# One sequence at a time through the MLP of a transformer layer

### What is the reference?

```python
B, S, HIDDEN, NQ, NKV, HD, INTER = 16, 128, 256, 8, 1, 32, 1024    # float32 throughout

def ada_rms(x, t, w, tw):
    n = x * jax.lax.rsqrt(jnp.mean(jnp.square(x), axis=-1, keepdims=True) + EPS)
    return n * (w * (1.0 + t @ tw.T))[:, None, :]

h = ada_rms(x, time_emb, ln1_w, ln1_tw)
q, k, v = h @ Wq.T, h @ Wk.T, h @ Wv.T          # 8 query heads, 1 key and value head of 32
q, k = apply_rope(q, pos_ids), apply_rope(k, pos_ids)
attn = softmax(q @ k.T / sqrt(HD))              # 128 x 128 for each head, no mask
x = x + (attn @ v) @ Wo.T
h = ada_rms(x, time_emb, ln2_w, ln2_tw)
return x + (jax.nn.silu(h @ Wg.T) * (h @ Wu.T)) @ Wd.T
```

### What was edited?

The MLP takes one sequence at a time. A gate or up product moves 128 columns; two j blocks share a bank half, a sequence's eight j blocks make two halves q in place of four steps of a pair, and the banks of halves and of the down product alternate with the sequence. The number of elementwise operations a sequence and their sizes stay. The bounds of the MLP weights are found in two rounds (gate and up, then down). The scaling of the weights in place goes; high and low halves are made from the unscaled weights with the scale as an operand, all low halves on VectorE instead of GpSimd. All five streams have new orders.

The core of the diff (of the new orders only TensorE's around the loop and at the end, and VectorE's loop; of these the added lines and what they stand among):

```diff
@@ -221,11 +222,23 @@
 
         def c_bank(t):
 
-            return mlp_bank[0] if isinstance(t, int) and t < 2 else bank_a[:]
+            return mlp_bank[0] if t == 0 else bank_a[:]
 
         def x2_bank(t):
 
-            return mlp_ps[:, 2 if second(t) else 3, 0]
+            return mlp_ps[:, 1 if t == 0 else 2 * ((t + 1) % 2) + 1, 0]
+
+        def gate_banks(t, q):
+
+            return 2 * ((t + q) % 2)
+
+        def down_bank(t):
+
+            return mlp_ps[:, 2 * (t % 2), 0]
+
+        def m_quarter(m, t, q):
+
+            return m[:, t % 2, HH * q:HH * q + HH].rearrange("p j t -> p (j t)").rearrange("p (k u) -> p k u", u=TOK)
 
         def head_bank(t, i):
 
...
-            def low_of_pair(m, q):
-                wait(pool, m_hi_done, NPAIR * m + q + 1)
-                nc.gpsimd.tensor_tensor(m_lo[:, 2 * q:2 * q + 2], act_m[q % 2], m_hi[:, 2 * q:2 * q + 2],
+            def low_of_half(t, q):
+                wait(pool, m_hi_done, 2 * t + q + 1)
+                nc.gpsimd.tensor_tensor(m_quarter(m_lo, t, q), act_m[q], m_quarter(m_hi, t, q),
                                         ALU.subtract).then_inc(m_lo_done, 1)
-
-            def weight_low(pieces):
-                for i in pieces:
-                    wide, hi, lo = mlp_w[i]
-                    if i in W_VECTOR:
-                        pool.wait_ge(w_hi_dve, i + 1)
-                    else:
-                        pool.wait_ge(w_hi_act, i + 1 - W_SCALAR[0])
-                    nc.gpsimd.tensor_tensor(lo, wide, hi, ALU.subtract).then_inc(w_lo_pool, 1)
 
...
-            def weight_high(pieces):
-                for i in pieces:
-                    wide, hi, lo = mlp_w[i]
-                    act.wait_ge(w_scaled, i + 1)
-                    nc.scalar.activation(hi, wide, ACT.Copy).then_inc(w_hi_act, 1)
-
-            def tanh_of_pair(m, q):
-                wait(act, gu_mm, NPAIR * m + q + 1)
-                wait(act, gate_done, NPAIR * m + q)
-                k = 2 * (q % 2)
-                if isinstance(m, int) and m == 0 and q == 0:
+            def weight_high(i):
+                wide, hi, lo = mlp_w[i]
+                n = 0 if i < len(halves) else 1
+                act.wait_ge(*((ld_wgu[i // 4], 16) if n == 0 else (ld_wd, 16)))
+                act.wait_ge(mlp_scale_done, n + 1)
+                nc.scalar.activation(hi, wide, ACT.Copy, scale=mlp_scale[:, n + 1:n + 2]).then_inc(w_hi_act, 1)
+
+            def tanh_of_half(t, q):
+                wait(act, gu_mm, 2 * t + q + 1)
+                wait(act, gate_done, 2 * t + q)
+                k = gate_banks(t, q)
+                if t == 0 and q == 0:
                     act.wait_ge(gate_scale_done, 1)
                 nc.scalar.activation(th, mlp_ps[:, k:k + 2, 0], ACT.Tanh, scale=gate_scale[:]).then_inc(tanh_done, 1)
 
-            def high_of_pair(m, q):
-                wait(act, m_done, NPAIR * m + q + 1)
-                wait(act, down_mm, 2 * m)
-                nc.scalar.activation(m_hi[:, 2 * q:2 * q + 2], act_m[q % 2], ACT.Copy).then_inc(m_hi_done, 1)
+            def high_of_half(t, q):
+                wait(act, m_done, 2 * t + q + 1)
+                wait(act, down_mm, t - 1)
+                nc.scalar.activation(m_quarter(m_hi, t, q), act_m[q], ACT.Copy).then_inc(m_hi_done, 1)
 
...
-            def turn_x2(t, s, pairs):
+            def turn_x2(t):
+                s = t % 2
                 wait(pe, x2n_done, t + 1)
-                if isinstance(t, int) and t < 2:
-                    wait(pe, ctx_done, 4)
-                if pairs is not None:
-                    wait(pe, m_done, pairs)
+                wait(pe, m_done, 2 * t - 1)
                 for c in range(C):
                     mm = nc.tensor.transpose(x2_bank(t)[:, c * S:(c + 1) * S], x2n[:, s, c * P:(c + 1) * P], ident_sb[:])
                 mm.then_inc(x2_turned, 1)
 
-            def mlp_piece(m, i, turned):
-
-                if i < 2 * J:
-                    j, which = divmod(i, 2)
-                    q = j // 2
-                    if i in (0, J) and isinstance(m, int) and m == 0:
-                        pe.wait_ge(w_lo_pool, 4 if i == 0 else 8)
-                    if i == 0:
-                        wait(pe, h2_lo_done, 2 * m + 2)
-                        wait(pe, y_done, 2 * m - 1)
-                    elif i == 2:
-                        wait(pe, y_done, 2 * m)
-                    elif i % 4 == 0:
-                        wait(pe, m_done, NPAIR * m + q - 1)
-                    if i == 14 and turned:
-                        wait(pe, h2_lo_done, 2 * m + 3)
-                    ps = mlp_ps[:, 2 * (q % 2) + j % 2, which].rearrange("p (b t) -> p b t", t=S)
+            def gate_piece(t, j):
+
+                q, k = divmod(j, HH)
+                if t == 0 and k == 0:
+                    pe.wait_ge(w_lo, 4 * q + 4)
+                if j == 0:
+                    wait(pe, h2_lo_done, t + 1)
+                    wait(pe, m_done, 2 * t)
+                elif j == HH:
+                    wait(pe, y_done, t)
+                    wait(pe, ctx_done, 4)
+                for which in range(2):
+                    ps = mlp_ps[:, gate_banks(t, q) + k // 2, which, k % 2 * S:(k % 2 + 1) * S]
                     for c in range(C):
                         cols = slice(j * P, (j + 1) * P)
                         mm = three_passes(ps, wgu_hi[:, c, which, cols], wgu_lo[:, c, which, cols],
-                                          h2_hi[:, bass.ds(2 * m, 2), c], h2_lo[:, bass.ds(2 * m, 2), c], c == 0, c == C - 1)
-                    if i % 4 == 3:
-                        mm.then_inc(gu_mm, 1)
-                else:
-
-                    s, k = ((0, 0), (0, 1), (1, 0), (0, 2), (1, 1), (1, 2), (0, 3), (1, 3))[i - 2 * J]
-                    if s == 0 and isinstance(m, int) and m == 0:
-                        pe.wait_ge(w_lo_pool, 9 + k)
-                    if s == 0 and k == 0:
-                        wait(pe, m_done, NPAIR * m + 3)
-                    if s == 0 and k == 3 and not turned:
-                        wait(pe, last_m_lo, 1)
-                    elif s == 0:
-                        wait(pe, m_lo_done, NPAIR * m + k + 1)
-                    for j in (2 * k, 2 * k + 1):
-                        tokens = slice(s * S, (s + 1) * S)
-                        mm = three_passes(mlp_ps[:, s, 0], m_hi[:, j, tokens], m_lo[:, j, tokens],
-                                          wd_hi[:, j], wd_lo[:, j], j == 0, j == J - 1)
-                    if k == 3:
-                        mm.then_inc(down_mm, 1)
+                                          h2_hi[:, t, c], h2_lo[:, t, c], c == 0, c == C - 1)
+                if k == HH - 1:
+                    mm.then_inc(gu_mm, 1)
+
+            def down_piece(t, k):
+
+                if t == 0:
+                    pe.wait_ge(w_lo, 9 + k)
+                if k == 0:
+                    wait(pe, m_done, 2 * t + 1)
+                if t == LAST and k == 2:
+                    wait(pe, last_m_lo, 1)
+                elif t < LAST or k < 2:
+                    wait(pe, m_lo_done, 2 * t + k // 2 + 1)
+                for j in (2 * k, 2 * k + 1):
+                    mm = three_passes(down_bank(t), m_hi[:, t % 2, j], m_lo[:, t % 2, j], wd_hi[:, j], wd_lo[:, j], j == 0, j == J - 1)
+                if k == 3:
+                    mm.then_inc(down_mm, 1)
 
...
+            project_out(1)
+            project_qkv(3)
+            gate_piece(0, 0)
+            gate_piece(0, 1)
+            gate_piece(0, 2)
+            gate_piece(0, 3)
+            gate_piece(0, 4)
+            gate_piece(0, 5)
             turn_probs(2, 0)
+            gate_piece(0, 6)
             turn_probs(2, 1)
+            gate_piece(0, 7)
+            turn_x2(1)
             context(2, 0)
+            down_piece(0, 0)
             context(2, 1)
             turn_qk(3)
+            down_piece(0, 1)
+            for n in range(1, STEADY):
+                gate_piece(n, 0)
+                gate_piece(n, 1)
+                turn_context(n + 1)
+                scores(n + 2)
+                gate_piece(n, 2)
+                gate_piece(n, 3)
+                project_out(n + 1)
+                down_piece(n - 1, 2)
+                down_piece(n - 1, 3)
+                turn_probs(n + 2, 0)
+                project_qkv(n + 3)
+                gate_piece(n, 4)
+                turn_probs(n + 2, 1)
+                turn_x2(n + 1)
+                gate_piece(n, 5)
+                gate_piece(n, 6)
+                gate_piece(n, 7)
+                context(n + 2, 0)
+                context(n + 2, 1)
+                down_piece(n, 0)
+                down_piece(n, 1)
+                turn_qk(n + 3)
...
+            gate_piece(15, 0)
+            gate_piece(15, 1)
+            gate_piece(15, 2)
+            down_piece(14, 2)
+            down_piece(14, 3)
+            gate_piece(15, 3)
+            gate_piece(15, 4)
+            gate_piece(15, 5)
+            gate_piece(15, 6)
```

(190 more changed lines are left out.)

763 lines of the change are left out of this document (262 added, 501 removed).

### What did one profiled run look like?

The page is one execution under the profiler, slowest core; times in us unless marked ns, Lnnn a source line. Parts: engine busy times, 40 slices in busy tenths (PEclk is TensorE's granted clock), DMA queues, the critical chain, the costliest instruction groups (busy, mean ns, idle before and its releaser), DMA issues.

```text
span 240.0 us, 6514 instructions
## 1 busy us (share of the span) xinstructions
PE 226.7 (94%) x2305; PEld 194.2 (81%) x2305; DVE 186.4 (78%) x492; ACT 172.9 (72%) x471; POOL 113.2 (47%) x210
## 2 busy tenths in 40 slices
PE   7999778699899999999999999999999999999995
PEld 4888556487687888988888888888888888988884
DVE  5488998788877898779877887798879878786253
ACT  3978656979686879778777878697959693953341
POOL 0236664595954267325752566236632672045140
PEclk9999997999999999999999999999999999999999
DMA  6995442000001000000001000100010001000101
GB/s 191 290 410 189 123 143 89 1 3 1 4 0 46 0 3 3 29 20 0 3 0 46 0 7 0 46 0 3 0 48 1 3 0 45 1 3 0 46 1 45
DMA packets 6416, 11.06 MB, mean 46 GB/s; under 512 B 1136, under 2 KB 2032, under 8 KB 6256
## 3 DMA queue, kind: packets, MB, share of 16 engines
q1 hardware_dynamic: 5952, 10.32, 12.4%
q10 hardware_dynamic: 432, 0.34, 0.5%
HBM read 8.55 MB, written 2.10 MB: 44 GB/s over the span
## 4 chain that ended last, share of the span: by engine, by line
PE 64%; ACT 8%; DVE 7%; issue 4%; POOL 1%; POOLq 0%; DVEq 0%; ACTq 0%
PE mlp_ps L746 15%; PE mlp_ps L747 14%; PE mlp_ps L748 14%; ACT probs L501 4%; PE half_ps L846 4%; PE half_ps L855 4%; PE mlp_ps L891 2%; PE half_ps L837 2%; DVE raw_max L1191 2%; DVE rope_s L1170 1%; PE bank_b L820 1%; PE bank_a L867 1%; ACT cT_hi L514 1%; PE bank_b L746 1%; PE bank_b L748 1%
## 5 line engine op out<-in xcount | busy, mean ns | idle before, releaser
L746 PE MATMUL mlp_ps<-h_hi,wgu_hi 128*128 128x256 f16 x256 | 69.9, 273 | 1.2 <-issue 0.6
L748 PE MATMUL mlp_ps<-h_hi,wgu_lo 128*128 128x256 f16 x256 | 69.8, 273 | 0.0
L747 PE MATMUL mlp_ps<-h_lo,wgu_hi 128*128 128x256 f16 x256 | 69.8, 273 | 0.0
L501 ACT ACTIVATE probs<-half_ps,minus_max,unscale 128x128 f32<-128x128 f32 x120 | 44.6, 468 | 5.6 <-DVE minus_max L1194 5.6
L352 POOL TENSOR_TENSOR m_lo<-wgu_sb,m_hi 128x512 f16<-128x512 f32 x31 | 36.0, 1163 | 23.2 <-ACT m_hi L550 23.2
L746 PE MATMUL mlp_ps<-wd_hi,m_hi 128*128 128x256 f16 x128 | 35.0, 274 | 0.0
L748 PE MATMUL mlp_ps<-wd_hi,m_lo 128*128 128x256 f16 x128 | 34.9, 273 | 0.0
L747 PE MATMUL mlp_ps<-wd_lo,m_hi 128*128 128x256 f16 x128 | 34.9, 273 | 0.0
L545 ACT ACTIVATE wgu_sb<-mlp_ps,gate_scale 128x512 f32<-128x512 f32 x32 | 21.9, 685 | 12.2 <-PE mlp_ps L748 12.2
L746 PEld LDWEIGHTS mlp_ps<-h_hi,wgu_hi 128*128 128x128 f16 x256 | 25.0, 98 | 5.6 <-issue 1.3
L1312 DVE SCALAR_TENSOR_TENSOR wgu_sb<-wgu_sb,mlp_ps 128x512 f32<-128x512 f32 x32 | 21.8, 683 | 8.0 <-ACT wgu_sb L545 7.9
(11 more groups left out here) (176 smaller groups left out, 558.8 us busy)
## 6 DMA issues: line engine op xcount, KB each, us to landing
wgu_sb<-in_wgu_dram SPq DMA_DIRECT2D x2, 1024.0 KB, 7.6
xT_sb<-in_xT_dram SPq DMA_DIRECT2D x7, 256.0 KB, 3.0
x_sb<-in_x_dram SPq DMA_DIRECT2D x7, 256.0 KB, 3.3
out_dram<-x_sb SPq DMA_DIRECT2D x7, 256.0 KB, 2.0
wd_sb<-in_wd_dram SPq DMA_DIRECT2D x1, 1024.0 KB, 10.6
tw_sb<-in_tw_dram SPq DMA_DIRECT2D x2, 256.0 KB, 3.7
wqkv_sb<-in_wqkv_dram ACTq DMA_DIRECT2D x1, 320.0 KB, 3.9
x_sb<-in_x_dram SPq DMA_DIRECT2D x2, 128.0 KB, 3.3
```

The costliest lines, as they stand in the source:

```text
L501: e = nc.scalar.activation(probs[:, h], head_bank(t, i)[:, (h % HH) * S:(h % HH + 1) * S], ACT.Exp, bias=minus_max[:, h:h + 1], scale=unsc ...
L746: nc.tensor.matmul(out_ap, a_hi, b_hi, start=first, stop=False)
L747: nc.tensor.matmul(out_ap, a_hi, b_lo, start=False, stop=False)
L748: return nc.tensor.matmul(out_ap, a_lo, b_hi, start=False, stop=last)
```

### How fast was the old version?

| | |
|---|---|
| time, median of 3 runs (lowest to highest) | 242.89 us (241.85 to 244.44) |
| time of the profiled execution | 241.78 us |
| its span in the trace | 240.0 us |
| TensorE matmul (PE) busy | 226.7 us, 94% |
| VectorE (DVE) busy | 186.4 us, 78% |
| ScalarE (ACT) busy | 172.9 us, 72% |
| GpSimd (POOL) busy | 113.2 us, 47% |
| chain that ended last, share of PE | 64% |
| mean granted clock of TensorE | 0.993 of full speed |
| one 512-element operation of the MLP on 128 partitions: tanh (ACT), each product (DVE), high half (ACT), low half (POOL) | 0.685, 0.683, 0.636, 1.163 us |

### What happened to the run time?

The edit cost 2.4% of the run time.

The changed kernel takes 247.88 us (median of 4 runs, 245.99 to 249.26) where the kernel before took 242.37 us beside it: a ratio of 1.0244, 95% interval 1.0137 to 1.0352. Run once more, unaltered, it took 247.0 us, a ratio of 1.0189 (1.0111 to 1.0267). So it is slower, by some 5 us. Ratios and their intervals are formed from fast executions alone, so they can differ by about half a per cent from the quotient of the two medians beside them.

The account below looks back on a forecast made before the run. From the first MLP matmul to the end TensorE was taken to bound the kernel. The sum was 242.9 + 4.6 (width) + 2 (drain) + 1 (loop) - 5 (start) = 245.5 us, range 239.5 to 250 us.

Parts of the forecast that it names:

- the narrower products: Gate and up products as 1536 matmuls of 128 columns, not 768 of 256: 88.3 us after 83.7, 4.6 us more.
- the drain: Behind the last gate products: about 3.5 us of elementwise operations, covered by two down pieces instead of six; 2 us more.
- The loop: Gate products waiting for the product of the sequence just before: bank waits add 1 to 2 us, 1 in the sum.
- The start: Before 48 us: MLP starts with one sequence done instead of two, turning TensorE's idle and filler time into work; 5 us less.
- way to the other side: Start 9 us earlier, VectorE freeing the first sequence sooner, loop staying full: 239.5 us; chance of over 1% faster 0.27.

### Why the prediction held, and which of its terms did not

The forecast was 245.5 us, slower, as the sum of four terms on a TensorE that is full from the first MLP matmul on. The time, 247.88 us (247.0 when run again), has its sign and lies in its range; three of the terms were mis-sized. That the sum came out as near as it did is in part luck: the narrower products were put 2.6 us too high and the drain 2.9 us too low, and the two errors stand against each other.

**Main cause: the drain.** The drain is the end of the pipeline, where the attention runs out. The kernel is slower mainly because in its last four sequences TensorE waits for the chain tanh, product, product, high half, low half of a single sequence with too few matmuls to run meanwhile. TensorE's idle time after 198 us, without the 2.7 us behind the last matmul, is 0.1 us before and 5.0 us after. With these operations shortened to 8 of 512 elements for sequences 12 to 15, the changed kernel took 241.9 us instead of 247.0; the same shortening in the kernel before brought nothing (244.1 us beside 242.3). The forecast named the mechanism but gave it 2 us, where it was 4.9. It looked at the last sequence only, and for that it was right: two waits, 1.44 and 0.70 us. But the same wait for a low half came at sequences 12, 13 and 14 as well (0.54, 0.72 and 0.88 us), and shorter waits for other operands make up the rest, 0.6 us. As the attention runs out (its last scores are made at 209.74 us, its last context product at 219.10) there is ever less to cover a chain: the pair had six down pieces (3.9 us) that needed nothing of the last step, one sequence has two (1.3 us). That cover is the lever was shown by moving 1.3 us of down products behind the last gate product, with a bank of the finished attention: the waits fell from 4.3 to 3.0 us. All of that came at the last sequence; whether another order would cover the waits of sequences 12 to 14 no run has tried.

**The width of the gate and up products.** The forecast put 0.0575 us on a step of 128 columns, 4.6 us in all: it took the step of the Gram product for that of the gate product. In the changed kernel 71 gate steps take 3.96 us, 0.0558 us each, and twice that is within 3% of the 0.1090 us of 256 columns: 2.0 us in all. With this width alone put into the kernel before, it took 244.75 us instead of 242.26, 2.2 us more (ratio 1.0092, 1.0056 to 1.0128); from its first MLP matmul to its last matmul it was only 1.1 us more. So 1 to 2 us is what the width costs, not 4.6. The term is 768 times a small difference (two narrow steps less one wide one), so a step that was 3% too long more than doubled it.

**The loop.** The forecast allowed 1 us for new waits on banks. In the loop TensorE waits for VectorE's product of the sequence before 11 times, 2.0 us in all, but other gaps closed. From one transpose of `x2n` to the next one of the same phase took 171.27 - 146.02 = 25.25 us for two sequences before (12.62 each) and takes 163.07 - 150.27 = 12.80 us for one after. Of these 0.18 us the width is 0.12. The idle time from 60 to 198 us grew by 0.55 us: the term was right within half a microsecond.

**The start.** The forecast gave back 5 us for an MLP that begins with one sequence done. The first MLP matmul came 3.4 us sooner (41.84 instead of 45.25 us) in the execution with the same mean clock as before, and 1.3 us sooner (43.94 us) in the other; and 1.1 us of new waits between 48 and 60 us took part of it back. (Even with equal means the starts are not quite equal: the clock was at half around 39 us in the kernel before and around 10 us in this execution.)

What bounds the gain is how far apart the first and the second sequence are ready. This is the last step of that on VectorE, the low halves of the MLP's input, two rows of the kernel before and one of the changed kernel:

```profile
40.48 0.61 DVE L1242 SCALAR_TENSOR_TENSOR h_lo<-mlp_ps,ada,h_hi 128x128 f16<-128x128 f32 x2 [0.39 <-ACT h_hi L529]
44.54 0.60 DVE L1242 SCALAR_TENSOR_TENSOR h_lo<-mlp_ps,ada,h_hi 128x128 f16<-128x128 f32 x2
```

```profile
41.14 0.60 DVE L1150 SCALAR_TENSOR_TENSOR h_lo<-mlp_ps,ada,h_hi 128x128 f16<-128x128 f32 x2
```

Before, the first sequence was ready at 41.09 us and the second, for which the pair waited, at 45.14. Not to wait for it was worth 4.05 us and no more, as long as the first came no sooner; it came at 41.74 us, 0.65 us later, and the first MLP matmul stands 0.1 us behind it. That leaves the 3.4 us; the forecast's 5 us, and the 9 us of its way to the other side, were not to be had from this wait. One reason for so little is to be read from TensorE's order: the attention of the second sequence, output projection and all, still stands ahead of the first MLP matmul, as in the kernel before. TensorE's timeline shows what else moved. Here is the kernel before:

```profile
17.24 0.62 PE L837 MATMUL half_ps<-k_st,q_st 64*128 64x128 f16 x16
18.80 2.00 PE L778 MATMUL bank_b<-wgu_sb 128*128 128x128 bf16 x32
20.64 1.08 PE L778 MATMUL bank_b<-wd_sb 128*128 128x128 bf16 x16
21.55 0.60 PE L846 MATMUL half_ps<-ident_sb,probs 128*128 128x128 f32 x4
```

And the changed kernel, second run:

```profile
18.53 0.62 PE L794 MATMUL half_ps<-k_st,q_st 64*128 64x128 f16 x16
19.08 2.01 PE L734 MATMUL bank_b<-wgu_sb 128*128 128x128 bf16 x32
21.48 0.71 PE L744 MATMUL bank_b<-ident_sb,tops 128*128 128x128 f32 x4 [0.38 <-DVE tops L1178]
22.82 1.08 PE L734 MATMUL bank_b<-wd_sb 128*128 128x128 bf16 x16
24.88 0.49 PE L744 MATMUL bank_b<-ident_sb,tops 128*128 128x128 f32 x2 [0.98 <-DVE tops L1178]
26.09 0.60 PE L803 MATMUL half_ps<-ident_sb,probs 128*128 128x128 f32 x4
```

From the scores of sequence 0 (first row) to the transpose of its probabilities (last row) it was 4.3 us and is 7.6 us: TensorE's new order puts both rounds of the weight bounds between them, with two waits for VectorE (0.38 and 0.98 us), and the projection of queries, keys and values of sequence 2, 1 us, which stood behind the transpose before. From there to the first MLP matmul it was 23.7 us and is 15.75, 8 us less, of which that projection is 1 us. So 7 us were gained behind the transpose, and 3.6 us lost ahead of it: 2.3 us between scores and transpose, 1.3 us by the later first score. That the order of the bounds is what costs them is read from the trace; no run put the old order back. VectorE's new work alone is not to blame: with its low halves of the weights cut to 8 elements or fewer, those 15.75 us became 15.31.

Sum: forecast 4.6 + 2 + 1 - 5 = 2.6 us, measured 2.0 + 4.9 + 0.55 + 1.1 - 3.4 = 5.15 us between executions that differ by 5.3.

### What carries over to other kernels?

Halving the unit of a software pipeline makes its start earlier, at most by the time that its second half is ready later than its first (here 4.05 us), but it halves the matmuls that cover the elementwise chain of a unit too; price the drain unit by unit, as chain length less the matmuls that are free to run, for every unit that has no other work beside it and not only for the last. A drain's wait can be bought back with order, if the bank of a product doesn't force it ahead of the next unit's products (here 4.3 us of waits became 3.0). Where a term is a small difference times a large count, take the step from the same form of instruction, or from a run of its own.

### What did the runs show of the hardware?

In the first profiled execution of the changed kernel the float16 gate products of 128 columns start every 55.8 ns (71 steps in 3.96 us, from 43.94 to 47.90 us, granted clock 1.00), each behind a weight load of 128x128 that takes 98 ns in the mean and overlaps the matmul ahead of it. In the kernel before, those of 256 columns start every 109 ns (29 steps in 3.16 us, granted clock 1.00), with a weight load for each as well. By these two steps 1536 products of 128 columns take 2.0 us more than 768 of 256 (85.7 beside 83.7 us), in a kernel of 242 us; with only this changed it took 2.2 us more (1.1 us more between its first MLP matmul and its last matmul). The 32 bfloat16 Gram products of the kernel before, which read every second 16 bits of float32 weights, start every 57.5 ns (granted clock 1.00 from 18.80 to 20.80 us).

Two operations of VectorE took longer than usual in one execution while GpSimd was filling memory. In the run that filled the low halves of the weights with zeros, GpSimd's two memsets (128x4096 and 128x2048 float16) took from 1.36 to 4.87 us and from 4.81 to 6.64 us. VectorE's CAST of 128x16 took 2.15 us there instead of the 0.17 of the changed kernel's second run, and ended at 4.91; a TENSOR_SCALAR of 128x256 took 1.40 us instead of 0.29, and ended at 6.80. A TENSOR_TENSOR of 128x256 that started between them, at 4.94 us, took 0.42 us, beside 0.43 in that second run. The two long operations make up 3.1 of the 3.2 us by which that run's bound terms came later. It is one execution, and no run isolates the memsets, so that they held VectorE up is not shown.

The granted clock differed between executions of the same kernel: its mean was 0.986, 1.0, 0.986 and 1.0 in the first four of the changed kernel, and 0.993, 1.0, 1.0 and 0.993 in the next four. In each of the eight profiled executions of this case it stood at 0.50 for some microseconds within the first 50 us and then at 1.00 until the last matmul. TensorE's windows of the changed kernel, first profiled execution:

```profile
12.00:16.00 4.00, 2.23 (x21) 1.85 (x19) 1.83 (x7) 1.38 (x6) 0.25 (x2) 0.96 1.05 400
16.00:20.00 4.00, 3.30 (x30) 2.45 (x30) 2.48 (x10) 2.96 (x10) 2.96 (x6) 0.50 0.89 359
```

TensorE was idle for 1.8 of 4 us in the first window and was granted 0.50 of full speed in the second; no run shows what lowers the clock. The 32 Gram products for the gate weights took 3.09 us there and 2.01 us in the second run, and the first MLP matmul stood at 43.94 instead of 41.84 us. So about 2 us of the 7.5 by which this one execution is longer than that of the kernel before read as the clock's and not the change's; no run held the clock to prove it.
